# Constant matmuls on TensorE ahead of and inside an attention, in a four-block transformer kernel

## The chip, the cores and the metric

The kernel runs on one core of a Trainium2 chip. The metric is the device time of one execution in microseconds; a kernel is timed several times and the median counts. A profiled execution has a time of its own and a span, from its first to its last recorded work.

## What is computed

The input `x` is 4 x 256 tokens of width 256, with a context of 4 x 256 tokens of width 64. Four blocks follow each other, each `x = x + tanh(gate) * block(layernorm(x))`:

```
x = x + tanh(g_xattn[0]) * xattn0(layernorm(x), ctx)   # sim = (p kv) kv^T, layernorm, softmax
x = x + tanh(g_ffn[0])   * moe0(layernorm(x))          # 32 experts, top 4, and 16 shared chunks
x = x + tanh(g_xattn[1]) * attention(layernorm(x), ctx, ctx)   # 32 query heads, 8 kv heads, head width 8
x = x + tanh(g_ffn[1])   * moe1(layernorm(x))          # 32 experts, top 6 of groups, and a shared one
```

All values are 32-bit floats. The change lies in the third block, the attention with 32 heads: for each batch of 256 tokens the scores of 256 queries and 256 keys per head, a softmax, and the product with the values.

## The kernel before, in words

One program with five instruction streams, written by hand: each engine has its own list of instructions, and semaphores tie them. TensorE's list (from line 703) sets the order of the matrix work; nothing is planned at run time but the expert of a block of tokens.

*The second block* sorts tokens into 63 blocks of 128 (`NBLK`) by an indirect DMA, runs each through its expert and chunk (`blocks`, lines 841 to 890), and stores the results. Then `gather(n)` on GpSimd fetches the four results of each of a tile's 128 tokens (semaphore `yk_in`), and `combine(n)` on VectorE (line 1389) adds them to `x` (semaphore `x_done[1]`, counted up once per tile of 128 tokens). ScalarE's copy of the last block's result counts up `y_saved` to `NBLK`.

*The attention* starts with tiles 0 and 1: layer normalisation on VectorE (`ln_stats`, `ln_apply`, semaphore `xn_ready`), `q_split` into a high and a low part (lines 1498 to 1501), then four `q_flip`: TensorE transposes four times each (line 707 is the helper that issues every transpose), and ScalarE copies the result to `qS` (`q_save`, line 636). Then work goes by *score units* and by *steps*:
- A score unit `s_mm(gs)` (line 1038) is two matmuls of 256 columns with 32 rows, into one of the PSUM banks 0 to 2. VectorE takes its row maxima (`unit_max`, line 1507, semaphore `max_done`), and unit gs waits for the maxima of unit gs - 3, whose bank it takes. There are 128 units. Eight units make a row of maxima; `max_flip` transposes it, VectorE negates it (line 1515), and a DMA of SyncE puts it beside the queries.
- A step (64 in all, 16 for each batch of 256 tokens) is, on TensorE: `st_mm(step)` (line 1064, four matmuls of 256 columns, scores the other way round with the maximum in them, banks 4 and 5); two score units ahead; `av_mm(step - 1)` (line 1084, eight instructions of 256 columns, the product with the values, into bank 6 or 7); and some transposes. `st_mm(step)` waits for the exponential of the step before (banks 4 and 5 are not doubled), and ScalarE's exponential (line 670) waits for `st_mm`.
- Every fourth step (step % 4 == 0) has a `max_flip`; step % 4 == 1 has ScalarE's `save_oq`, which copies bank 6 or 7 out; step % 4 == 2 has `o_flip` (four transposes), whose result VectorE adds to `x` (`add_o`). Steps 2, 3, 5, 7, 15, 17, 19, 21, 31, 33, 35 and 37 have a `q_flip` for a later tile as well, and ScalarE's `q_save` behind it. Steps 1, 6 and 22 have the `combine` of two more tiles on VectorE; units are only taken up to step 55. In the last 16 steps the routing of the fourth block runs in between.

Banks 6 and 7 are written in turn: the four steps of group q = step // 4 go to bank 6 + q % 2. Before attention these two banks belong to the transposes of the second block. `ones` is a 128 x 128 tile of 16-bit floats that only the dispatch of the second block reads.

*The fourth block* (`experts`, from line 898) follows on TensorE's list directly behind the last step.

Of the kernel before, what the change touches and what calls it, by code (L numbers as in the profile page):

```python
# [16 lines left out]
P = 128  # L17
# [3 lines left out]
NT = T // P  # L21
# [8 lines left out]
TOP0, TOP1, GROUPS, GTOP = 4, 6, 8, 4  # L30
# [7 lines left out]
NBLK = (T * TOP0 + E * (P - 1)) // P  # L38
# [15 lines left out]
def build(nc, x_d, ctx_d, ctxT_d, wkT_d, rows_d, router_d, ident_d, select_d, order_d, we_d, wc_d, w1_d, out_d, xs_d, ys_d,  # L54
          cw1_d):
    with ExitStack() as ctx:
        def sb(name, shape, dt=F32):
            return ctx.enter_context(nc.sbuf_tensor(name, shape, dt))

        def sem(name):  # L60
            return ctx.enter_context(nc.semaphore(name))

        psum = ctx.enter_context(nc.psum_tensor("psum", [P, 8, 512], F32))
        bank = [psum[:, i, :] for i in range(8)]
# [43 lines left out]
        ones = sb("ones", [P, P], BF16)  # L108
# [91 lines left out]
        var_ready, rstd_ready, xn_ready = sem("var_ready"), sem("rstd_ready"), sem("xn_ready")  # L200
# [19 lines left out]
        y_ready, y_saved, weight_ready = sem("y_ready"), sem("y_saved"), sem("weight_ready")  # L220
        y_out = [sem("y_out0"), sem("y_out1")]
        yk_in = [sem("yk_in%d" % i) for i in range(2)]
# [15 lines left out]
        x_done = [sem("x_done_A"), sem("x_done_B"), sem("x_done_D")]  # L238
# [464 lines left out]
        def _(pe):  # L703
            def flip(out, src, inc=None):

                n = src.shape[0]
                ins = pe.transpose(out, src, ident[0:n, 0:n])  # L707
                if inc is not None:
                    ins.then_inc(inc, 1)
# [99 lines left out]
            def logits_flip(h):  # L809
                pe.wait_ge(lgT_saved, h + 1)  # L810
                pe.wait_ge(lmax_ready, 1 + h)
                for n in range(4 * h, 4 * h + 4):
                    flip(bank[2][:, n * E:(n + 1) * E], cwT[:, n * P:(n + 1) * P],
                         logits_ready if n % 4 == 3 else None)
# [193 lines left out]
            def bank3_free():  # L1008

                pe.wait_ge(qT_saved, flips["q"])  # L1010
                if flips["m"]:
                    pe.wait_ge(mT_saved, flips["m"])
                if flips["o"]:
                    pe.wait_ge(ot_read, flips["o"])

            def q_flip(u):

                n, jh = u // 2, u % 2
                pe.wait_ge(qtok_ready, 3 * (n + 1))
                if u >= 4:  # L1020
                    bank3_free()
                elif u >= 2:
                    pe.wait_ge(qT_saved, u - 1)
                for jj in range(4):
                    src = q_tok[:, n % 2, 4 * jh + jj].rearrange("p g c -> p (g c)")
                    to = bank[QBANK[u] if u < 4 else 3]
                    flip(to[:, jj * P:(jj + 1) * P], src, qT_ready if jj == 3 else None)
                flips["q"] += 1

            def s_mm(gs):  # L1030

                b, jp, st, g = gs // 32, gs // 8 % 4, gs // 4 % 2, gs % 4
                pe.wait_ge(qT_saved, 2 * (2 * b + st + 1))
                if gs >= 3:
                    pe.wait_ge(max_done, gs - 2)
                for jj in range(2):
                    j = 2 * jp + jj
                    last = pe.matmul(bank[gs % 3][:, jj * S:(jj + 1) * S],  # L1038
                                     qS[32 * g:32 * g + 32, j, (2 * b + st) * P:(2 * b + st + 1) * P],
                                     kS[32 * g:32 * g + 32, j, b * S:(b + 1) * S], start=True, stop=True)  # L1040
                last.then_inc(s_ready, 1)

            def max_flip(mq):

                b, q = mq // 4, mq % 4
                pe.wait_ge(max_done, 8 * (mq + 1))
                bank3_free()
                for st in range(2):
                    flip(bank[3][0:QH, st * P:(st + 1) * P],
                         row_max[:, 2 * b + st, 2 * q:2 * q + 2].rearrange("p j g -> p (j g)"),  # L1050
                         mT_ready if st == 1 else None)
                flips["m"] += 1

            def st_mm(step):

                b, q, gp, tc = step // STEPS, step // 4 % 4, step // 2 % 2, step % 2
                if step % 4 == 0:
                    pe.wait_ge(mrow_in, 32 * (step // 4 + 1))
                if step:
                    pe.wait_ge(exp_done, step)  # L1060
                for jj in range(2):
                    for gi in range(2):
                        g, j = 2 * gp + gi, 2 * q + jj
                        last = pe.matmul(bank[4 + gi][:, jj * S:(jj + 1) * S],  # L1064
                                         kS[32 * g:32 * g + 32, j, b * S + tc * P:b * S + (tc + 1) * P],
                                         qS[32 * g:32 * g + 32, j, b * S:(b + 1) * S], start=True, stop=True)
                last.then_inc(st_ready, 1)
# [22 lines left out]
            def o_flip(qi):  # L1090

                pe.wait_ge(oq_saved, qi + 1)
                bank3_free()
                ot = bank[3].rearrange("p (s j h c) -> p s j h c", s=2, j=2, h=2)
                for st in range(2):
                    for gp in range(2):
                        flip(ot[:, st, :, gp], oq[:, qi % 2, gp * S + st * P:gp * S + (st + 1) * P],
                             ot_ready if st and gp else None)
                flips["o"] += 1

            for u in range(4):
                q_flip(u)
            for gs in range(8):
                s_mm(gs)
            max_flip(0)
            for gs in range(8, 15):
                s_mm(gs)
            st_mm(0)
            for gs in range(15, 16):
                s_mm(gs)  # L1110
            for step in range(NSTEP):
                b, k = step // STEPS, step % STEPS
                if step:
                    st_mm(step)
                ahead = 8 * (step // 4 + 2) + 2 * (step % 4)
                if ahead < 32 * NB:
                    s_mm(ahead)
                    s_mm(ahead + 1)
                if step >= 1:
                    av_mm(step - 1)  # L1120
                if step in QFLIP_AT:
                    q_flip(QFLIP_AT[step])
                if step % 4 == 0 and step // 4 + 1 < 4 * NB:
                    max_flip(step // 4 + 1)
                if step % 4 == 2 and step > 4:
                    o_flip(step // 4 - 1)
                if b == NB - 1 and k == D_FLIP:
                    x_flip(1, 0)
                if b == NB - 1 and k == D_LOGITS:
                    logits(0)  # L1130
                if b == NB - 1 and k == D_ROUTE:
                    logits_flip(0)
# [525 lines left out]
```

## Time and profile before

| | us |
|---|---|
| median of 3 timed runs | 723.37 |
| lowest, highest | 713.35, 725.28 |
| the profiled execution | 712.25 |
| its span | 710.4 |
| TensorE busy (matmuls) in it | 574.9 (81%) |
| VectorE busy | 423.5 (60%) |
| ScalarE busy | 216.5 (30%) |
| mean granted clock of TensorE | 0.863 of full |

PE is TensorE, PEld its weight loads, DVE VectorE, ACT ScalarE, POOL GpSimd, SP SyncE. Matmuls overlap in the records, and their ends are modelled, so the busy time of TensorE is not its work. PEclk is the granted clock: 1.0 is 2.4 GHz and 0.5 is 1.2 GHz; a value between is a mean over a stretch that had both.

### The profile page before, as it was taken

To read this page: it belongs to the slowest core of one execution; us is meant where nothing else is said; L and a number is where in the kernel's file an instruction comes from. 1 tells how busy PE (TensorE), PEld (TensorE's weight loads), DVE (VectorE), ACT (ScalarE), POOL (GpSimd) and SP (SyncE) were. 2 spreads that over 40 slices of the span, in tenths; PEclk is the share of its full clock that TensorE was granted. 3 is DMA by queue.
4 is the path that set the end of the run, shared out by engine and by line. 5 is a ranking of instruction groups with operands and counts; after the bars stand their busy time and mean duration, and the time that the engine had idled before them with its cause. 6 is when DMAs were issued, how large, how long until landed. Compare 5 with 4: busy or idle time off the path is not lost.

```text
span 710.4 us, 11375 instructions
## 1 busy us (share of the span) xinstructions
PE 574.9 (81%) x3663; PEld 447.8 (63%) x3663; DVE 423.5 (60%) x1037; ACT 216.5 (30%) x427; POOL 138.5 (19%) x132
## 2 busy tenths in 40 slices
PE   5846200999999999924779979886899999999997
PEld 3435100888888888813434435443679989899986
DVE  4772500233233323326877799977658888888887
ACT  2563100333333333311244647755411111111110
POOL 1120475000000000046233000011312222222220
PEclk9955555899999999975565889997889999999999
DMA  9999123232233323232012000000034444444442
GB/s 334 428 396 370 54 104 111 67 97 90 90 98 95 93 90 97 76 104 66 17 47 60 2 2 3 2 3 15 19 114 137 141 143 134 133 133 133 133 135 87
DMA packets 43875, 79.07 MB, mean 111 GB/s; under 512 B 5659, under 2 KB 32443, under 8 KB 43068
## 3 DMA queue, kind: packets, MB, share of 16 engines
q1 hardware_dynamic: 30876, 60.92, 25.4%
q10 hardware_dynamic: 9888, 9.24, 3.8%
q0 software_dynamic: 3072, 8.39, 3.7%
q8 instruction: 24, 0.39, 0.2%
q14 instruction: 15, 0.12, 0.1%
HBM read 56.51 MB, written 21.89 MB: 110 GB/s over the span
## 4 chain that ended last, share of the span: by engine, by line
PE 69%; DVE 14%; POOL 6%; ACT 4%; issue 4%; DMA 2%; SPq 0%; DVEq 0%; ACTq 0%
PE psum L947 13%; PE psum L919 13%; PE psum L707 10%; PE psum L868 8%; PE psum L861 6%; POOL xs_scratch L389 4%; PE psum L887 4%; PE psum L889 4%; PE psum L1084 3%; PE psum L1064 3%; DVE row_max L1507 2%; ACT ex L670 2%; DVE x L1389 2%; PE psum L1038 2%; DVE bn L1163 1%
## 5 line engine op out<-in xcount | busy, mean ns | idle before, releaser
L1507 DVE TENSOR_REDUCE row_max<-psum 128x2 f32<-128x512 f32 x128 | 81.4, 684 | 16.1 <-PE psum L1038 16.0
L670 ACT ACTIVATE ex<-psum 128x1024 f32<-128x1024 f32 x64 | 65.5, 1024 | 57.4 <-PE psum L1064 56.3
L367 POOL TENSOR_TENSOR w_lo<-w_raw,w_hi 128x512 fp32r<-128x512 f32 x34 | 53.2, 1565 | 150.4 <-ACT w_hi L512 150.4
L1368 DVE TENSOR_TENSOR act<-gated,psum 128x96 f32<-128x96 f32 x63 | 16.0, 255 | 92.7 <-ACT gated L611 92.7
L402 POOL DMA_INDIRECT yk<-ys_scratch,slot_of x32 | 31.4, 982 | 199.1 <-DMA ys_scratch<-yb 190.0
L1378 DVE COPY actT<-psum 128x256 f32<-128x256 f32 x63 | 26.8, 425 | 70.9 <-PE psum L707 70.9
L512 ACT ACTIVATE w_hi<-w_raw 128x512 fp32r<-128x512 f32 x34 | 21.5, 632 | 155.7 <-PE psum L947 155.7
L868 PE MATMUL psum<-w_c,xTb 128*128 x252 | 65.7, 384 | 0.0
L707 PE MATMUL psum<-ident,xg 128*128 128x128 f32 x126 | 24.6, 279 | 44.3 <-DMA xg<-xs_scratch 44.3
L1459 DVE SCALAR_TENSOR_TENSOR product<-psum,cwB 128x512 f32<-128x512 f32 x64 | 44.3, 692 | 19.0 <-PE psum L919 15.9
L707 PE MATMUL psum<-ident,k_tok 128*128 128x128 f32 x128 | 26.7, 367 | 34.9 <-DVE k_tok L1501 20.7
L861 PE MATMUL psum<-w_e,xTb 128*128 x252 | 54.1, 338 | 0.2 <-ACT xTb L603 0.2
L1038 PE MATMUL psum<-kS,qS 32*128 32x256 f32 x256 | 42.1, 355 | 14.8 <-DVE row_max L1507 14.4
L707 PEld LDWEIGHTS psum<-ident,xg 128*128 128x128 f32 x126 | 17.8, 142 | 51.0 <-issue 44.6
L1084 PE MATMUL psum<-ex,v 128*32 128x256 f32 x512 | 48.4, 456 | 0.5 <-ACT ex L670 0.5
L707 PEld LDWEIGHTS psum<-ident,k_tok 128*128 128x128 f32 x128 | 19.9, 188 | 45.1 <-DVE k_tok L1501 22.0
L611 ACT ACTIVATE gated<-psum 128x224 f32<-128x224 f32 x63 | 22.5, 357 | 84.5 <-PE psum L868 84.5
L947 PEld LDWEIGHTS psum<-w_hi,act_hi 128*128 128x128 f32 x272 | 42.3, 193 | 8.6 <-issue 2.5
L919 PE MATMUL psum<-xT_hi,w_hi 128*128 128x512 f32 x136 | 46.7, 425 | 1.0 <-POOL w_lo L367 1.0
L868 PEld LDWEIGHTS psum<-w_c,xTb 128*128 128x128 f32 x252 | 43.7, 193 | 3.3
L1466 DVE TENSOR_TENSOR act_lo<-product,act_hi 128x512 fp32r<-128x512 f32 x64 | 44.3, 693 | 2.2
L1461 DVE SCALAR_TENSOR_TENSOR product<-psum,product 128x512 f32<-128x512 f32 x64 | 44.3, 692 | 2.2
(197 smaller groups left out, 1135.9 us busy)
## 6 DMA issues: line engine op xcount, KB each, us to landing
cwB<-cw_scratch SPq DMA_DIRECT2D x31, 512.0 KB, 4.0
w_e<-in_we SPq DMA_DIRECT2D x4, 2560.0 KB, 22.8
w_raw<-in_w SPq DMA_DIRECT2D x34, 256.0 KB, 3.8
xs_scratch<-yb ACTq DMA_DIRECT2D x1, 8064.0 KB, 68.1
xg<-xs_scratch SPq DMA_DIRECT2D x63, 128.0 KB, 2.2
ys_scratch<-yb SPq DMA_DIRECT2D x63, 128.0 KB, 1.7
w_c<-in_wc SPq DMA_DIRECT2D x2, 3072.0 KB, 26.3
out_x<-x SPq DMA_DIRECT2D x4, 256.0 KB, 2.4
```

Of the source, the lines that this page charges most:

```text
L367: pool.tensor_tensor(w_lo[:, slot, :], w_raw[:, slot, :], w_hi[:, slot, :].bitcast(F32), ALU.subtract).then_inc(wlo_done, 1)
L670: sc.activation(ex[:, step % 3], psum[:, 4:6, :].rearrange("p g (j s) -> p (g j) s", j=2), ACT.Exp, scale=SCORE_SCALE).then_inc(exp_done, 1)
L707: ins = pe.transpose(out, src, ident[0:n, 0:n])
L861: pe.matmul(to, xTb[:, b % 2, k], w_e[:, bass.ds(e0 + 2 * INTER0 * k, 2 * INTER0)], start=(k == 0), stop=(k == KC - 1), skip_group_check=True)
L868: last = pe.matmul(to, xTb[:, b % 2, k], w_c[:, bass.ds(c0 + 2 * P * k, 2 * P)], start=(k == 0), stop=(k == KC - 1), skip_group_check=True)
L919: last = pe.matmul(bank[h], wp[:, slot, D + k * P:D + (k + 1) * P], xp[:, k, h * HALF:(h + 1) * HALF], start=(m == 0), stop=(m == 5))
L947: last = pe.matmul(bank[4 + n // 2][:, (n % 2) * D:(n % 2 + 1) * D], ap[:, h, tt * P:(tt + 1) * P], wp[:, slot, 0:D], start=first and n % ...
L1038: last = pe.matmul(bank[gs % 3][:, jj * S:(jj + 1) * S], qS[32 * g:32 * g + 32, j, (2 * b + st) * P:(2 * b + st + 1) * P], kS[32 * g:32 * ...
L1084: last = pe.matmul(bank[6 + qi % 2][at:at + QW, gp * S:(gp + 1) * S], v1[:, 2 * b + tc, 2 * q + jj], ex[:, step % 3, 2 * gi + jj, :], star ...
L1459: ve.scalar_tensor_tensor(gated, bank[h], 0.0, w, ALU.max, ALU.mult).then_inc(gated_done, 1)
L1461: ve.scalar_tensor_tensor(act, bank[h], 0.0, gated, ALU.max, ALU.mult).then_inc(act_done, 1)
L1507: ve.tensor_reduce(row_max[:, 2 * b + st, 2 * jp:2 * jp + 2, g], bank[gs % 3].rearrange("p (j t) -> p j t", j=2), AX.X, ALU.max).then_inc( ...
```

## The change

TensorE multiplies the tile `ones` by itself, 512 columns at a time, with weights of 128 x 128, into a PSUM bank that is free at that point; nobody reads the result. It does so at four places of its list:
- ahead of the first `q_flip`: it waits for the last block's result and for the gathers of tile 0, multiplies 16 times into bank 6, waits for `combine(0)`, multiplies 16 times more, and then waits for the first normalised tile;
- behind each of the score units 3 to 7, and behind each of 8 to 14, twice;
- in each step, between the score units and `av_mm(step - 1)`: once where step % 4 is 0 or 1, not at all at 2, twice at 3, into bank 6 or 7, whichever has been copied out.

That is 32 + 24 + 64 = 120 matmuls. No other engine's list changes.

```diff
--- before.py
+++ after.py
@@ -1098,13 +1098,27 @@
                              ot_ready if st and gp else None)
                 flips["o"] += 1
 
+            def keep_warm(count, into):
+
+                for _ in range(count):
+                    pe.matmul(bank[into], ones[:], ones[:].unsqueeze(1).broadcast_to([P, 4, P]), start=True, stop=True)
+
+            pe.wait_ge(y_saved, NBLK)
+            pe.wait_ge(yk_in[0], 16 * TOP0)
+            keep_warm(16, 6)
+            pe.wait_ge(x_done[1], 1)
+            keep_warm(16, 6)
+            pe.wait_ge(xn_ready, 2 * NT + 1)
             for u in range(4):
                 q_flip(u)
             for gs in range(8):
                 s_mm(gs)
+                if gs >= 3:
+                    keep_warm(2, 6)
             max_flip(0)
             for gs in range(8, 15):
                 s_mm(gs)
+                keep_warm(2, 6)
             st_mm(0)
             for gs in range(15, 16):
                 s_mm(gs)
@@ -1116,6 +1130,7 @@
                 if ahead < 32 * NB:
                     s_mm(ahead)
                     s_mm(ahead + 1)
+                keep_warm((1, 1, 0, 2)[step % 4], 6 + (step // 4 + (step % 4 > 1)) % 2)
                 if step >= 1:
                     av_mm(step - 1)
                 if step in QFLIP_AT:
```

## Rows read from the trace of the kernel before

**Rows 1.** The page's slices (40 equal ones, tenths of each), whole span.
```profile
PE   5846200999999999924779979886899999999997
...
PEclk9955555899999999975565889997889999999999
```

**Rows 2.** Table of 4-us stretches: engines' busy time, clock, DMA share, GB/s.
```profile
core 0: us, PE busy (x) PEld busy (x) DVE busy (x) ACT busy (x) POOL busy (x), PEclk, DMA share, GB/s
...
328.00:332.00 4.00, 3.81 (x22) 2.92 (x20) 0.58 (x3) 2.38 (x4) 3.09 (x4) 0.60 0.37 106
...
360.00:364.00 4.00, 3.81 (x36) 1.81 (x32) 2.58 (x4) 2.85 (x4) 0.82 (x1) 0.76 0.26 68
...
388.00:392.00 4.00, 4.00 (x28) 2.54 (x28) 2.07 (x5) 1.80 (x3) 0.00 (x0) 0.50 0.00 0
...
488.00:492.00 4.00, 3.00 (x9) 2.25 (x10) 3.72 (x12) 0.42 (x1) 1.26 (x1) 0.52 0.24 66
```

**Rows 3.** Timeline of attention's start: start, us, engine, line, operation, idle before.
```profile
316.13 2.05 DVE L1389 SCALAR_TENSOR_TENSOR x<-yk,weight_of,x 128x256 f32<-128x256 f32 x4 [9.68 <-DMA yk<-ys_scratch,slot_of]
...
327.61 3.76 PE L707 MATMUL psum<-ident,k_tok 128*128 128x128 f32 x16 [20.43 <-DVE k_tok L1501]
...
331.41 0.60 ACT L636 ACTIVATE qS<-psum 128x512 fp32r<-128x512 f32 x1 [0.18 <-PE psum L707]
...
331.84 4.88 DVE L1507 TENSOR_REDUCE row_max<-psum 128x2 f32<-128x512 f32 x8 [3.42 <-PE psum L1038]
```

**Rows 4.** Timeline of ScalarE, its exponentials in attention.
```profile
354.33 1.02 ACT L670 ACTIVATE ex<-psum 128x1024 f32<-128x1024 f32 x1
...
363.14 1.03 ACT L670 ACTIVATE ex<-psum 128x1024 f32<-128x1024 f32 x1
...
373.97 1.02 ACT L670 ACTIVATE ex<-psum 128x1024 f32<-128x1024 f32 x1 [6.30 <-PE psum L1064]
...
397.35 1.03 ACT L670 ACTIVATE ex<-psum 128x1024 f32<-128x1024 f32 x1
...
433.22 1.02 ACT L670 ACTIVATE ex<-psum 128x1024 f32<-128x1024 f32 x1 [0.60 <-PE psum L1064]
...
435.09 1.02 ACT L670 ACTIVATE ex<-psum 128x1024 f32<-128x1024 f32 x1
436.71 1.02 ACT L670 ACTIVATE ex<-psum 128x1024 f32<-128x1024 f32 x1 [0.59 <-PE psum L1064]
...
439.03 1.03 ACT L670 ACTIVATE ex<-psum 128x1024 f32<-128x1024 f32 x1
440.66 1.02 ACT L670 ACTIVATE ex<-psum 128x1024 f32<-128x1024 f32 x1 [0.59 <-PE psum L1064]
442.36 1.02 ACT L670 ACTIVATE ex<-psum 128x1024 f32<-128x1024 f32 x1 [0.68 <-PE psum L1064]
443.98 1.02 ACT L670 ACTIVATE ex<-psum 128x1024 f32<-128x1024 f32 x1 [0.59 <-PE psum L1064]
...
445.59 1.02 ACT L670 ACTIVATE ex<-psum 128x1024 f32<-128x1024 f32 x1
```

**Rows 5.** The page's group of weight loads; TensorE's timeline of 128x512 matmuls.
```profile
L947 PEld LDWEIGHTS psum<-w_hi,act_hi 128*128 128x128 f32 x272 | 42.3, 193 | 8.6 <-issue 2.5
...
515.79 1.06 PE L919 MATMUL psum<-xT_lo,w_hi 128*128 128x512 f32 x2
516.65 1.05 PE L919 MATMUL psum<-xT_hi,w_lo 128*128 128x512 f32 x2
...
522.81 0.62 PE L919 MATMUL psum<-xT_lo,w_hi 128*128 128x512 f32 x2
523.27 0.63 PE L919 MATMUL psum<-xT_hi,w_lo 128*128 128x512 f32 x2
```

**Rows 6.** Timeline of TensorE in steps 40 and 41.
```profile
442.49 0.64 PE L1084 MATMUL psum<-ex,v 128*32 128x256 f32 x8
...
443.44 0.39 PE L1064 MATMUL psum<-qS,kS 32*128 32x256 f32 x2
...
445.05 0.38 PE L1064 MATMUL psum<-qS,kS 32*128 32x256 f32 x2 [0.34 <-ACT ex L670]
```

## The prediction

> **What bounds the kernel now.** I read the page first, by slices. TensorE is busy in every slice from the eighth on, but its granted clock is not constant: 9 (tenths) through the dispatched experts, 7 in slice 18, then 5, 5, 6, 5, then 8, 8, then 9 in slices 25 to 27, 7, 8, 8 in 28 to 30, and 9 to the end [rows 1]. Slices 19 to 28 hold the second attention, which the change touches. A table of stretches says more [rows 2]: in 360 to 364 the clock comes back (0.76); in 388 to 392 it is half (0.50, 1.2 GHz) although TensorE is busy for all of the 4 us. So a half clock is not only a matter of an idle engine.
>
> Then the timeline around attention's start [rows 3]. TensorE waits 20.43 us for the first queries, which stand behind gathers and VectorE's work (combine(0) begins at 316.13). It then does 16 transposes in 3.76 us. In 328 to 332 the granted clock averages 0.60 [rows 2], so it rose near the end of those transposes. ScalarE's last copy of flipped queries starts at 331.41 and VectorE's first eight maxima start at 331.84 and take 4.88 us, 0.61 each, without a gap: from there to the first step VectorE sets the pace, not TensorE.
>
> Last, the exponentials of ScalarE, one per step, whose starts are the step's clock [rows 4]. Full clock (steps 35 to 42, 433.22 to 445.59): the intervals are 1.87, 1.62, 2.32, 1.63, 1.70, 1.62 and 1.61. Half clock: steps 9 to 18 start at 373.97 and 397.35, nine intervals of 23.38 us in all, 2.60 each; steps 3 to 6 start at 354.33 and 363.14, three intervals of 8.81. At half clock TensorE sets the pace; at full clock an exponential (1.02), the score matmuls and the wait between them do, with TensorE close behind.
>
> **The price of one constant matmul.** The trace before has none. The nearest rows are the experts' 128x512 matmuls of one pass with 128x128 weights: a pair starts 0.86 us before the next at half clock (515.79, 516.65) and 0.46 at full (522.81, 523.27) [rows 5]. So 0.43 and 0.23 us each.
> These matmuls use every row, each has a weight load of its own, the experts' loads of that size take 0.19 in the mean [rows 5], and they still start 0.23 apart: so the load is hidden under the matmul before, and I take 0.23. If it were not, the price would be 0.23 + 0.19 = 0.42; that is a rival below.
> The Trainium skill's "TensorE: Matmul & The Clock Gate", section "The mechanism", has the rule of that rival: a weight load overlaps matmuls under way only where the row groups differ. By it the sum below would be 725; by the rows it is 712, and the rows speak against the rule for this kind of matmul.
>
> **Part 1, 32 matmuls ahead of the queries.** The first 16 wait for the last block and for the first gathers, so they can begin at about 316.1, when combine(0) begins; the second 16 wait for combine(0), done at 318.2, long before the first 16 end. All at half clock: 32 x 0.43 = 13.8, to 329.9, 2.3 us later than the queries' 327.61. All at full: 7.4, to 323.5. I take 13 at half and 19 at full: 5.6 + 4.4 = 10, to 326.1, so nothing is delayed. The gain: the 16 transposes run at full clock and ScalarE's four copies of 0.60 stand back to back from the first flip (about 328.25), so the last one ends at 330.65 instead of 332.01: -1.35 us. Bounds -1.35 and +2.3.
>
> **Part 2, 24 matmuls among the first scores** (two behind each of 12 scores units). Hidden while VectorE's 0.61 per unit is the pace. Two cost 0.46 at full clock; the unit's own two matmuls of 256 columns cost half a 512-column one each, 0.23: 0.69 in all, 0.08 over VectorE. 12 x 0.08 = +1.0. At half clock it is 1.16 to 1.38 against 0.61: 12 x 0.55 = +6.6, or more. Bounds 0 and +6.6, +1.0 taken, as part 1 hands over a running engine. Parts 1 and 2: -0.35.
>
> **Part 3, four matmuls per four steps, 64 in all.** (a) Steps that already had full clock. At full clock a step whose number is a multiple of four (step 40) has matmuls without a break: attention's second product at 442.49, behind it the flip of the maxima, the next scores at 443.44, just when the exponential is over (442.36 + 1.02 = 443.38) [rows 4, 6]. A matmul more is 0.23 of delay; there are eight such steps before the last scores (20, 28 to 52): 1.84. In the next step (41) the score matmuls of 445.05 had waited 0.34 after TensorE was free: its one matmul is hidden. The third of four gets none. The last of four gets two, 0.46 against the same 0.34 of slack: 0.1 each, seven steps, 0.7. Where queries are flipped, the flip stands behind the added matmuls and ScalarE's copy of it stands ahead of the next exponential (the intervals 1.87 and 2.32): all is paid, 3 x 0.46 + 3 x 0.23 = 2.07. Sum +4.6; bounds 0 and 38 x 0.23 = +8.7.
> (b) Steps 9 to 17, at half clock before. With intervals of full clock from the same kinds of step (1.61, 1.63, 1.70, 1.62, 1.61, 1.63, 1.87, 1.62, 2.32) they come to 15.6, and with their matmuls (0.1 + 3 x 0.23 + 0.46) to 16.8, against 23.4: -6.6 if the clock is full throughout. If it stays half, nine matmuls cost up to 9 x 0.43 = +3.9. It can't be full from the start: combine(4) and (5) leave TensorE without work ahead of step 9, and one group of matmuls per step in program order doesn't fill that wait. The matmuls added are full-width work in a stretch where the engine was busy but at half clock. I take one third at half and two thirds at full: +1.3 - 4.4 = -3.1.
> (c) Steps 3 to 5: 8.81 against 5.81 + 0.92, -2.1 at best; +1.7 (4 x 0.43) at worst. In the same thirds: -0.8.
> (d) Behind attention: the clock is 0.52 in 488 to 492, at the first shared expert [rows 2]. Seven matmuls in the last eight steps, where no scores run ahead and TensorE waits for exponentials, may keep it full a little longer. I take -0.5; bounds -2 and 0.
>
> **Sum** against the profiled execution, 712.25 us (a span of 710.4): -0.35 + 4.6 - 3.1 - 0.8 - 0.5 = -0.15, so **712 us**. That execution is the fastest kind: the three timed runs are 713.35, 723.37 and 725.28, with a median 11 us above it. I read this spread as the clock's: a step takes 12.4/7 = 1.77 at full clock and 2.60 at half [rows 4], so an execution in which 13 more steps stay at half clock is 11 us longer. The trace of one execution can't show it. The change makes it less likely to miss one, so I take 712 for its median too, 1.6% below the median before. About 2% is what a measurement of this kernel tells from no change.
>
> **Rivals.**
> - *Forecast*, 712 (708 to 716), chance 0.42.
> - *The clock stays full wherever TensorE has work*: (b) and (c) at their best, (a) at 3.0, the end at -2: 712.25 - 0.35 - 2.1 - 6.6 + 3.0 - 2 = 704. For it: 360 to 364 shows that the same kinds of step have brought the clock back [rows 2], and the change adds to them. Against: the waits at the combines stay. 0.33.
> - *The spread is not the clock's* but that of the loads and of the gathers ahead of attention, which one profile can't show: then the change gives its small difference to a median of 723, 718 to 724. 0.13.
> - *The weight loads of the constants are not hidden*: 0.19 more for each matmul that is paid, 31 in (a), 13 in (b) and (c) and 24 in part 2: 68 x 0.19 = 13, so 725. Against: the rows at full clock [rows 5]. 0.04.
> - *The constants cost more than the clock they buy.* The place is the 12 score units and the flips: from the point where two constants and a unit take more than VectorE's 0.61, each unit is paid, and at half clock it is. If the added matmuls don't lift the clock: 712.25 + 2.3 + 6.6 + 3.9 + 1.7 + 8.7 = 735, slower than before. For it: 388 to 392, busy throughout at half clock. 0.08, half of it beyond 2%.
> - *It does nothing*: excluded, since 120 matmuls on an engine that the steps wait for move something, but the sum may well cancel; that is the forecast.
>
> **The numbers.** Range 703 to 724: it holds the forecast, the full clock and the spread from elsewhere, and leaves out the costly end and a little at the bottom. Faster by over 2% is below 708.9: the second case and 0.05 of the first, 0.38. Slower by over 2% is above 737.8: 0.04. Within 2%: 0.58.
>
> **What would show it.** Right: matmuls of 0.23 to 0.43 from 316 on with the clock up before 327; last copy of queries near 330.7; the first maxima still 0.61 to 0.69 apart; four steps at full clock near 6.9 us where there is no flip of queries, against 6.6; fewer us at half clock in 372 to 396. Wrong: first maxima 1.1 apart (half clock there), exponentials from step 9 still 2.6 or more apart, or steps 38 to 55 longer by over 0.3 each. The forecast fails most simply if the steps 9 to 17 take the clock at once, or never.

## The result and the profile after

| | before | after |
|---|---|---|
| median of 12 runs, us | 722.6 | 721.33 |
| lowest, highest | 707.17, 725.28 | 712.9, 729.04 |
| the profiled execution, its span | 712.25, 710.4 | 713.89, 712.1 |
| mean granted clock of the profiled execution | 0.863 | 0.892 |

After over before is 1.0135, with a 95% interval of 1.0086 to 1.0185: by this ratio the kernel is 1.35% slower, a change of under 2%. It leaves out executions over 1.5% above the fastest of their kernel, and so compares the four executions of before at 707 to 714 with ten of the twelve of after; the medians of all 12 are equal within 0.2%. Both readings are taken up below. Forecast were 712 and -1.6%.

The page of the changed kernel by slices. Where before had 7, 5, 5, 6, 5, 8, 8 in slices 18 to 24 [rows 1], it has 7, 9, 7, 7, 9, 8, 6:

```profile
PE   5755102999999999947779799996899999999997
...
PEclk9855555999999999979779869999889999999999
```

The clock was bought, and the span still did not fall. The table of 4-us stretches of the changed kernel (engines' busy time, clock, DMA share, GB/s) shows where:

```profile
core 0: us, PE busy (x) PEld busy (x) DVE busy (x) ACT busy (x) POOL busy (x), PEclk, DMA share, GB/s
316.00:320.00 4.00, 4.00 (x20) 1.75 (x18) 3.00 (x6) 0.00 (x0) 1.70 (x3) 0.96 0.04 15
348.00:352.00 4.00, 3.56 (x20) 2.16 (x22) 3.32 (x9) 0.60 (x1) 3.20 (x4) 0.50 0.17 46
376.00:380.00 4.00, 4.00 (x44) 1.86 (x42) 3.71 (x8) 2.23 (x3) 3.09 (x4) 1.00 0.36 102
388.00:392.00 4.00, 3.59 (x43) 1.92 (x41) 3.85 (x10) 3.03 (x4) 0.00 (x0) 1.00 0.03 6
412.00:416.00 4.00, 4.00 (x29) 2.19 (x27) 2.43 (x6) 1.68 (x2) 0.00 (x0) 0.50 0.00 0
...
488.00:492.00 4.00, 2.16 (x22) 0.73 (x20) 3.72 (x16) 1.94 (x3) 1.22 (x1) 1.00 0.00 0
```

In 316 to 320 the clock is up (0.96), as intended, where before it came up only in 328 to 332. In 376 to 380 and 388 to 392 it is full; before it was half in both, with TensorE busy for all of the 4 us [rows 2 for the second]. But in 348 to 352 and 412 to 416 it is half: these stretches lie behind the waits for the combines of steps 1 and 22, and there the constants run at half clock too. In 488 to 492 it is full, 0.52 before.

**Attention's start.** Timeline of the changed kernel (start, us, engine, line, operation, idle before):

```profile
312.01 9.17 PE L1104 MATMUL psum<-ones 128*128 128x512 bf16 x32 [9.16 <-DMA yk<-ys_scratch,slot_of]
...
323.41 1.07 PE L707 MATMUL psum<-ident,k_tok 128*128 128x128 f32 x8 [2.23 <-DVE k_tok L1516]
...
325.48 1.09 ACT L636 ACTIVATE qS<-psum 128x512 fp32r<-128x512 f32 x2 [0.32 <-PE psum L707]
```

The 32 constants take 9.17 us (10 were forecast), from 312.01 on; the first flips take 1.07 for eight, and ScalarE's last pair of copies ends at 326.57. Counted from ScalarE's copy of the last expert block (302.89, before 307.22) that is 23.7 against 24.8 before [rows 3]: -1.1, forecast -1.35.

**The score units.** TensorE's timeline, then VectorE's, of two units:

```profile
330.12 0.51 PE L1038 MATMUL psum<-kS,qS 32*128 32x256 f32 x2
330.55 0.60 PE L1104 MATMUL psum<-ones 128*128 128x512 bf16 x2
331.09 0.29 PEld L1038 LDWEIGHTS psum<-kS,qS 32*128 32x128 f32 x2 [0.42 <-issue]
331.09 0.50 PE L1038 MATMUL psum<-kS,qS 32*128 32x256 f32 x2
```

```profile
330.66 0.69 DVE L1522 TENSOR_REDUCE row_max<-psum 128x2 f32<-128x512 f32 x1 [0.28 <-PE psum L1038]
331.62 0.69 DVE L1522 TENSOR_REDUCE row_max<-psum 128x2 f32<-128x512 f32 x1 [0.27 <-PE psum L1038]
```

Unit to constants 0.43, constants to the next unit 0.54: 0.97 from unit to unit, and VectorE, which took 0.61 for each and never waited [rows 3], now waits for every one (0.28 and 0.27). The forecast had 0.69. The weight loads of the next unit begin only at 331.09, together with its matmuls and 0.54 behind the first constant.

**The steps.** ScalarE's exponentials, first and last of steps 3 to 6 and of 9 to 18, then steps 35 to 42, which had full clock before as well:

```profile
352.09 1.02 ACT L670 ACTIVATE ex<-psum 128x1024 f32<-128x1024 f32 x1
...
362.51 1.03 ACT L670 ACTIVATE ex<-psum 128x1024 f32<-128x1024 f32 x1
...
373.39 1.02 ACT L670 ACTIVATE ex<-psum 128x1024 f32<-128x1024 f32 x1 [5.82 <-PE psum L1064]
...
390.54 1.03 ACT L670 ACTIVATE ex<-psum 128x1024 f32<-128x1024 f32 x1
```

```profile
433.42 1.02 ACT L670 ACTIVATE ex<-psum 128x1024 f32<-128x1024 f32 x1 [0.59 <-PE psum L1064]
...
435.84 1.02 ACT L670 ACTIVATE ex<-psum 128x1024 f32<-128x1024 f32 x1
437.65 1.02 ACT L670 ACTIVATE ex<-psum 128x1024 f32<-128x1024 f32 x1 [0.79 <-PE psum L1064]
...
440.11 1.03 ACT L670 ACTIVATE ex<-psum 128x1024 f32<-128x1024 f32 x1
441.74 1.02 ACT L670 ACTIVATE ex<-psum 128x1024 f32<-128x1024 f32 x1 [0.59 <-PE psum L1064]
443.51 1.02 ACT L670 ACTIVATE ex<-psum 128x1024 f32<-128x1024 f32 x1 [0.75 <-PE psum L1064]
445.45 1.02 ACT L670 ACTIVATE ex<-psum 128x1024 f32<-128x1024 f32 x1 [0.92 <-PE psum L1064]
...
447.07 1.02 ACT L670 ACTIVATE ex<-psum 128x1024 f32<-128x1024 f32 x1
```

Steps 3 to 6 take 10.42 (8.81 before), steps 9 to 18 take 17.15 (23.38 before) [rows 4]. The intervals of steps 35 to 41 are 2.42, 1.81, 2.46, 1.63, 1.77, 1.94 and 1.62; before 1.87, 1.62, 2.32, 1.63, 1.70, 1.62 and 1.61 [rows 4]. In step 40 TensorE is again without a break, with the constant in between:

```profile
443.70 0.39 PE L1104 MATMUL psum<-ones 128*128 128x512 bf16 x1
444.02 0.64 PE L1084 MATMUL psum<-ex,v 128*32 128x256 f32 x8
444.59 0.38 PE L707 MATMUL psum<-ident,row_max 128*8 128x128 f32 x2
444.91 0.38 PE L1064 MATMUL psum<-qS,kS 32*128 32x256 f32 x2
```

The constant of 443.70 pushes the second product to 444.02, the flip of the maxima to 444.59 and the next scores to 444.91, 0.38 behind the end of the exponential (443.51 + 1.02 = 444.53). Before, they started 0.06 behind it [rows 6].

**Where the time went.** To compare traces, each is measured from the start of ScalarE's copy of the last expert block. In the first column stands that start; then the time to the first exponential, the stretches between exponentials (by step number), the time from the last exponential to the end, and the sum of all stretches. Each line is one trace; the names are those of the experiments below.

| kernel | last copy at | to step 0 | 0-9 | 9-18 | 18-29 | 29-56 | 56-63 | behind | sum |
|---|---|---|---|---|---|---|---|---|---|
| before | 307.2 | 34.4 | 32.4 | 23.4 | 25.0 | 47.8 | 15.4 | 224.9 | 403.2 |
| before, second (e7) | 305.8 | 34.7 | 32.7 | 23.8 | 31.7 | 52.2 | 16.0 | 222.8 | 413.9 |
| before, third (e12) | 302.5 | 34.3 | 32.3 | 23.4 | 25.0 | 49.1 | 16.1 | 222.0 | 402.3 |
| after | 302.9 | 37.1 | 33.4 | 17.2 | 31.1 | 51.2 | 14.9 | 224.3 | 409.2 |
| after, second (e10) | 302.2 | 45.5 | 31.8 | 17.4 | 27.0 | 51.2 | 14.9 | 221.4 | 409.1 |
| e1, part 1 | 302.7 | 33.2 | 33.4 | 23.3 | 28.0 | 47.9 | 18.6 | 221.2 | 405.7 |
| e2, part 2 | 305.5 | 47.3 | 31.6 | 23.4 | 25.0 | 48.9 | 16.2 | 222.1 | 414.6 |
| e3, part 3 | 305.5 | 34.8 | 34.3 | 17.2 | 31.1 | 51.2 | 14.9 | 224.4 | 407.9 |
| e4, parts 1 and 3 | 305.9 | 34.0 | 35.2 | 17.2 | 31.1 | 51.2 | 14.9 | 224.2 | 407.8 |
| e8, part 1, part 3 in 9-17 | 310.4 | 33.2 | 33.4 | 17.3 | 28.0 | 52.4 | 17.7 | 225.7 | 407.8 |
| e5, part 1, part 2 with 32 rows | 310.8 | 35.6 | 32.4 | 23.7 | 31.7 | 52.2 | 15.9 | 224.3 | 415.8 |
| e6, fills of 12 | 308.2 | 34.4 | 27.4 | 23.8 | 27.0 | 53.0 | 17.2 | 222.5 | 405.4 |
| e11, fills of 12, 18, 18 | 306.6 | 34.0 | 27.4 | 16.2 | 24.0 | 47.8 | 17.7 | 224.2 | 391.3 |
| e9, these and some steps | 302.1 | 33.2 | 27.4 | 17.4 | 24.4 | 49.2 | 17.1 | 222.7 | 391.5 |

Between the first trace of before and the first of after: +2.7 to the first exponential, +1.0 up to step 9, -6.2 in 9 to 18, +6.1 in 18 to 29, +3.4 in 29 to 56, -0.5 and -0.6 behind: +6.0 in all. The profiled execution of after hides 4.3 of it, since its last expert block ended that much earlier. The firmest number of the table is the column 9-18: 17.2 to 17.4 in the six traces of after, e3, e4, e8, e9 and e10, whose constants stand in these steps, and 23.3 to 23.8 in the seven that have neither them nor a whole fill (before three times, e1, e2, e5, e6).

### The profile page after: what moved, and what is told of

Read it like the earlier page. It is cut to its first block, busy times and chain, and to the rows that moved or that the text cites. A ratio compares the mean times of both kernels' runs of the same rounds, so it can differ in the third digit from the quotient of the medians.

```text
span 712.1 us, 11617 instructions
## 1 busy us (share of the span) xinstructions
PE 593.9 (83%) x3783; PEld 447.4 (63%) x3783; DVE 424.9 (60%) x1037; ACT 216.6 (30%) x427; POOL 138.6 (19%) x132
## 4 chain that ended last, share of the span: by engine, by line
PE 72%; DVE 13%; POOL 5%; issue 3%; ACT 3%; DMA 2%; SPq 0%; DVEq 0%; ACTq 0%
PE psum L947 13%; PE psum L919 13%; PE psum L707 9%; PE psum L868 8%; PE psum L861 6%; POOL xs_scratch L389 4%; PE psum L887 4%; PE psum L889 4%; PE psum L1084 4%; PE psum L1064 3%; PE psum L1104 3%; PE psum L1038 2%; DVE x L1404 2%; DVE row_max L1522 1%; DMA router<-in_router 1%
## 5 line engine op out<-in xcount | busy, mean ns | idle before, releaser
L1383 DVE TENSOR_TENSOR act<-gated,psum 128x96 f32<-128x96 f32 x63 | 16.1, 255 | 92.4 <-ACT gated L611 92.4
L402 POOL DMA_INDIRECT yk<-ys_scratch,slot_of x32 | 31.6, 988 | 198.8 <-DMA ys_scratch<-yb 189.7
L707 PE MATMUL psum<-ident,xg 128*128 128x128 f32 x126 | 24.8, 279 | 43.8 <-DMA xg<-xs_scratch 43.8
L1038 PE MATMUL psum<-kS,qS 32*128 32x256 f32 x256 | 38.5, 329 | 13.6 <-DVE row_max L1522 13.6
L707 PEld LDWEIGHTS psum<-ident,xg 128*128 128x128 f32 x126 | 17.7, 143 | 50.9 <-issue 44.1
L1104 PE MATMUL psum<-ones 128*128 128x512 bf16 x120 | 41.0, 426 | 9.2 <-DMA yk<-ys_scratch,slot_of 9.2
L1084 PE MATMUL psum<-ex,v 128*32 128x256 f32 x512 | 45.5, 430 | 0.0
L947 PE MATMUL psum<-w_hi,act_hi 128*128 128x256 f32 x272 | 44.5, 287 | 0.6 <-DVE act_hi L1479 0.6
```

The source lines that it names most:

```text
L947: last = pe.matmul(bank[4 + n // 2][:, (n % 2) * D:(n % 2 + 1) * D], ap[:, h, tt * P:(tt + 1) * P], wp[:, slot, 0:D], start=first and n % ...
L1038: last = pe.matmul(bank[gs % 3][:, jj * S:(jj + 1) * S], qS[32 * g:32 * g + 32, j, (2 * b + st) * P:(2 * b + st + 1) * P], kS[32 * g:32 * ...
L1084: last = pe.matmul(bank[6 + qi % 2][at:at + QW, gp * S:(gp + 1) * S], v1[:, 2 * b + tc, 2 * q + jj], ex[:, step % 3, 2 * gi + jj, :], star ...
L1104: pe.matmul(bank[into], ones[:], ones[:].unsqueeze(1).broadcast_to([P, 4, P]), start=True, stop=True)
```

## The experiments

Theory A: the loss is made of constants that are paid, at the score units above all, and attention's clock is what moves the whole time from one execution to the next. Rivals: the constants ahead or in the steps are themselves the loss; or the spread is made ahead of attention.

**e1, part 1 alone.**

```diff
+            pe.wait_ge(y_saved, NBLK)
+            pe.wait_ge(yk_in[0], 16 * TOP0)
+            keep_warm(16, 6)
+            pe.wait_ge(x_done[1], 1)
+            keep_warm(16, 6)
+            pe.wait_ge(xn_ready, 2 * NT + 1)
```

> Only part 1, the 32 matmuls ahead of the queries. All stretches are measured from the start of ScalarE's copy of the last block's result (before: 307.22 to the first exponential 34.4, to the last exponential 178.3, to the end 403.2; after: 37.1, 184.9, 409.2). Theory A (the loss is made of matmuls that are paid, in the score units above all): part 1 alone is free and gives what it gave in the changed kernel, the first exponential at 33.0 to 33.5, and the rest as before, to the end 400 to 403. Theory B (the constants ahead are themselves the loss, since they leave the clock in another phase for what follows): to the end 405 or more. If the whole times of this kernel spread over 10 us as those of before and after do, while the stretch from the last block on varies by under 3 us, the spread is made ahead of the blocks and is not attention's clock.

Measured: median 715.92 of 4 beside 713.5 of 7 of the kernel before, ratio 1.0078 (0.999 to 1.0166). No difference is shown by the times. To the first exponential 33.2, as A has it. To the end 405.7, as B has it, but the +2.5 does not stand near the constants: it is +1.0 up to step 9, +3.0 in steps 18 to 29 and +3.2 in 56 to 63, less 3.7 behind them, in steps whose instructions are those of before. Part 1 gives 1.1 us where it stands; the rest of attention differs in which stretches have half clock, as it does between two traces of before (e7).

**e2, part 2 alone.**

```diff
             for gs in range(8):
                 s_mm(gs)
+                if gs >= 3:
+                    keep_warm(2, 6)
             max_flip(0)
             for gs in range(8, 15):
                 s_mm(gs)
+                keep_warm(2, 6)
```

> Only part 2, two constants behind each of 12 score units. Theory A: each of these units takes 0.97 us as in the changed kernel if the clock is full, and 1.3 to 1.5 if it is half, against 0.61 without them: the first exponential at 38.3 or later, +4 to +9, and nearly all of that is still there at the end. Theory B (VectorE's pace hides them as long as the clock is full, and the changed kernel lost elsewhere): first exponential at 35.5 or earlier.

Measured: median 722.28 beside 713.5, ratio 1.018 (1.0119 to 1.0241), the only one of the three parts whose interval lies above one. To the first exponential 47.3, +12.9, as A has it. TensorE's timeline, at half clock:

```profile
343.52 0.79 PE L1038 MATMUL psum<-kS,qS 32*128 32x256 f32 x2
344.25 1.03 PE L1104 MATMUL psum<-ones 128*128 128x512 bf16 x2
345.21 0.79 PE L1038 MATMUL psum<-kS,qS 32*128 32x256 f32 x2
```

0.73 + 0.96 = 1.69 for a unit, even more than A's 1.3 to 1.5. The 24 constants did not lift the clock there in this trace, and 11.4 of the 12.9 us are still there at the end (414.6 against 403.2).

**e3, part 3 alone.**

```diff
                     s_mm(ahead + 1)
+                keep_warm((1, 1, 0, 2)[step % 4], 6 + (step // 4 + (step % 4 > 1)) % 2)
```

> Only part 3, four constants per four steps. Theory A: first exponential as before (34.4); four steps at full clock without flips of queries 7.1 against 6.65 before; steps 9 to 18 near 17 if the clock has come back there and 27 if not; the sum of both signs leaves the end within 3 us of before. Theory B (the steps' constants are what makes the kernel slower): the end at 406 or later.

Measured: median 715.76 beside 713.5, ratio 1.0065 (0.9979 to 1.015). Steps 9 to 18 take 17.2; the end is at 407.9, 4.7 above the first trace of before and 6.0 below the second. By its number B holds (406 or later) and A's bound of 3 us is missed; but B compares with a kernel that has two ends itself, and the ratio shows no loss.

**e4, parts 1 and 3.** The changed kernel without part 2's lines.

> The change without part 2 (parts 1 and 3). Theory A: the first exponential at 33.0 to 33.5, four us ahead of the changed kernel, and the whole 4 us below it: the end at 405 against 409.2, if the clock is kept in the same stretches. Theory B: part 2 is hidden or is given back at the first combine, where VectorE sets the pace: the end at 408 or more.

Measured: median 710.45 beside 713.5, ratio 1.0014 (0.993 to 1.0099). First exponential at 34.0, 3.2 ahead of the changed kernel (A: 4); the end at 407.8, close to B's 408 and not A's 405. Part 2 is therefore worth 1.4 of the 6.0 us in the trace of after: steps 0 to 9, with the combine in them, take 35.2 here and 33.4 after, which gives 1.8 back, as B had it. Of the shares of the result this is the one that depends most on the execution: alone, in e2, part 2 still costs 11.4 at the end.

**e5, part 2 with constants of 32 rows.** Parts 1 and 2, with at the units

```diff
+                r = 96
                 for _ in range(count):
-                    pe.matmul(bank[into], ones[:], ones[:].unsqueeze(1).broadcast_to([P, 4, P]), start=True, stop=True)
+                    pe.matmul(bank[into], ones[r:r + 32, :], ones[r:r + 32, :].unsqueeze(1).broadcast_to([32, 4, P]),
+                              start=True, stop=True)
```

> Parts 1 and 2, but the constants behind the score units take only rows 96 to 127 of the tile, 32 rows like the units themselves, with the same 512 columns and 128 weight columns. In the changed kernel a unit of parts 1 and 2 took 0.97 us at full clock: 0.43 from the unit to its constants, 0.54 from the constants to the next unit. Theory A (the weight loads of two neighbours can't overlap when one uses all rows): with three of four units in other rows than the constants, the period falls to VectorE's 0.61 to 0.69 for these, and the first exponential comes near 34 from the last block's copy instead of 37. Theory B (it is the streaming of 2 x 512 columns and the drain behind it): the period stays above 0.9. If the clock falls to half here, the periods say nothing and only the order of the loads does.

Measured, TensorE's timeline while the clock was full:

```profile
335.43 0.60 PE L1105 MATMUL psum<-ones 32*128 32x512 bf16 x2
335.68 0.18 PEld L1038 LDWEIGHTS psum<-kS,qS 32*128 32x128 f32 x1
335.71 0.35 PE L1038 MATMUL psum<-kS,qS 32*128 32x256 f32 x1
335.87 0.37 PE L1105 MATMUL psum<-ones 32*128 32x512 bf16 x1
...
336.31 0.35 PE L1038 MATMUL psum<-kS,qS 32*128 32x256 f32 x1
```

A unit's pair of constants starts 0.44 behind the last one's (335.43, 335.87), the unit's matmuls run beside them, and the units start 0.60 apart (335.71, 336.31), VectorE's pace: the 0.97 is gone, with the same count of columns. The unit's weight load begins 0.25 behind the first constant (335.68) and no longer 0.54. For the period A holds and B falls, though on the first four of these units alone: from 337.1 on the clock was half, and the first exponential came at 35.6 (A: 34). What the trace does not separate is whether the weight loads or the matmuls themselves make the difference; both overlap once the rows differ. One execution, 728.41, the end at 415.8.

**e6, fills of the waits.** Part 1, and nothing else of the change but

```diff
                     s_mm(ahead)
+                    keep_warm({2: 12, 8: 12, 24: 12}.get(step, 0), 6 + (step // 4) % 2)
                     s_mm(ahead + 1)
```

> Part 1, no constants at units, none in each step; instead 12 constants between the two score units of steps 2, 8 and 24, just where TensorE stands still for 4.1 us behind a combine. Theory A (the clock is lost in these three waits, and steps 3 to 6, 9 to 18 and 25 to 29 run at half clock for it): the clock stays full behind each, the three stretches fall from 8.8, 23.4 and 6.7 to 9.7 us to 5.8, 15.6 and 6.6, and from the last block to the end it is 403.2 - 1.1 - 3.0 - 7.8 = 391, some 1.6% below before. Theory B (the constants come too early or too late in the wait, or attention's own matmuls don't keep the clock): the clock is lost all the same and the end stays at 402 or more; if a fill runs at half clock it takes 5.2 us against a wait of 4.1 and adds 1 us.

The fill of step 2 overwrites bank 6, which holds a partial product of attention; the time of the instructions is not touched by that. Measured: median 712.69 of 4 beside 713.32 (715.33, 710.05, 718.42 and 692.79; the trace is of the first). Steps 0 to 9 take 27.4 instead of 32.4 (3 to 6: 5.8), as A has it, but 9 to 18 take 23.8, as B has it. TensorE's timeline of the fill of step 8, and the stretches around it:

```profile
363.94 2.76 PE L1104 MATMUL psum<-ones 128*128 128x512 bf16 x12
368.13 0.48 PE L1038 MATMUL psum<-kS,qS 32*128 32x256 f32 x2 [1.43 <-DVE row_max L1519]
```

```profile
364.00:368.00 4.00, 2.70 (x13) 1.03 (x12) 3.79 (x12) 0.90 (x1) 0.53 (x1) 1.00 0.00 0
368.00:372.00 4.00, 3.79 (x36) 1.97 (x36) 3.98 (x9) 1.60 (x3) 3.12 (x4) 0.72 0.23 67
372.00:376.00 4.00, 4.00 (x30) 2.04 (x28) 2.65 (x6) 1.83 (x2) 2.86 (x4) 0.50 0.38 102
```

The fill ends at 366.70; the unit behind it waits 1.43 us more for VectorE; and the clock falls in 368 to 372 and is half in 372 to 376. Not every execution lost it so: the one of 692.79 is 17 to 26 us shorter than the other three and shorter than all of e9 with its fuller fills, so it seems to have kept the clock. It was not traced.

**e11, the same with 18 constants in steps 8 and 24** (and the fill of step 2 in bank 7).

```diff
-                    keep_warm({2: 12, 8: 12, 24: 12}.get(step, 0), 6 + (step // 4) % 2)
+                    keep_warm({2: 12, 8: 18, 24: 18}.get(step, 0), 7 if step == 2 else 6)
```

> The same fills (12, 18, 18) with part 1 and no constants in the steps. With fills of 12, which left 1.4 to 1.6 us of each wait empty, the clock fell right behind the second and third. Theory A (the rest of the wait made it fall): with 18 it stays full behind steps 8 and 24, steps 9 to 18 take 16 and 25 to 29 take 6.7. Theory B (attention's own steps behind the wait are too thin to hold it): it falls within 4 us all the same and 9 to 18 takes 20 or more.

```profile
362.00 4.06 PE L1104 MATMUL psum<-ones 128*128 128x512 bf16 x18
366.18 0.46 PE L1038 MATMUL psum<-kS,qS 32*128 32x256 f32 x2
```

```profile
364.00:368.00 4.00, 3.87 (x34) 1.68 (x36) 3.90 (x11) 0.00 (x0) 1.98 (x3) 1.00 0.00 0
368.00:372.00 4.00, 3.48 (x40) 2.00 (x44) 3.91 (x10) 2.87 (x4) 3.09 (x4) 1.00 0.37 107
372.00:376.00 4.00, 3.33 (x42) 1.47 (x34) 3.83 (x8) 2.72 (x4) 3.09 (x4) 1.00 0.41 113
```

The fill now takes 4.06 us and the unit starts 0.12 behind it, with no wait; the clock stays full. Steps 9 to 18 take 16.2, 18 to 29 take 24.0, and the end is at 391.3: A. One execution, 699.74. One trace beside one trace does not show that the last third of the wait made the difference, since e6 had an execution as fast; e9, with the same fills, is the test of it.

**e7 and e12, the kernel before, twice more.** No edit.

> The kernel before once more, for a second trace of it. If the spread of its whole times (706.8 to 725.3) is made ahead of the last block, the stretch from there to the end is 403.2 within 1 us, and the last block's copy stands elsewhere than at 307.2. If it is attention's clock, that stretch moves by several us, with the steps 3 to 29 or the first steps of the fourth block.

> The kernel before, a third trace: from the last block's copy to the end 403 or 414, or between, with the whole difference in steps 6 to 56 and the first steps of the fourth block; if it is all ahead of the last block's copy, the spread is not attention's.

Measured: 721.47 and 706.58. The stretch from the last block's copy to the end is 413.9 and 402.3. The stretches of e7:

```profile
388.00:392.00 4.00, 4.00 (x30) 2.23 (x30) 1.90 (x4) 2.32 (x3) 0.00 (x0) 0.50 0.00 0
420.00:424.00 4.00, 3.97 (x28) 2.55 (x28) 2.58 (x6) 1.64 (x3) 0.00 (x0) 0.50 0.00 1
436.00:440.00 4.00, 4.00 (x35) 1.90 (x34) 2.18 (x4) 2.14 (x3) 0.00 (x0) 0.50 0.02 4
```

By its records TensorE is busy throughout these stretches and has half the clock. From step 9 to about 440 it was full only ahead of the wait for the combines of step 22 (1.00 in 408 to 412), where the first trace of before had it from 396 to 410 and from 417 on, the intervals of [rows 4] from step 35 on among them. The difference of the two, 10.7, is 6.7 in steps 18 to 29 and 4.4 in 29 to 56. So in these three traces attention's clock separates 721 from 712 and 707, and the place of the last block's copy (307.2, 305.8, 302.5; 302.1 to 310.8 over all traces) makes the rest.

**e8, part 1 and part 3 in steps 9 to 17 alone.**

```diff
-                keep_warm((1, 1, 0, 2)[step % 4], 6 + (step // 4 + (step % 4 > 1)) % 2)
+                keep_warm((1, 1, 0, 2)[step % 4] if 8 < step < 18 else 0, 6 + (step // 4 + (step % 4 > 1)) % 2)
```

> Parts 1 and 3, with part 3 in steps 9 to 17 alone (nine constants of 64). Theory A (part 3 gains in these steps because its constants bring the clock back, and is paid everywhere else): steps 9 to 18 at 17.2 as in all kernels with part 3, steps 3 to 6, 18 to 24 and 29 to 56 as before (8.8, 10.8, 47.8), so the end at 403.2 - 1.1 - 6.2 = 396. Theory B (the clock came back in 9 to 18 for what the earlier steps' constants did): steps 9 to 18 stay near 23.

Measured: 9 to 18 in 17.3: these nine constants bring the clock back themselves, A. But the end is at 407.8, not 396: the clock was lost again at the combine of step 22, and 18 to 29 and 29 to 56 take 28.0 and 52.4. The median is 720.6 of 4, the lowest 706.43.

**e9, fills, and part 3 in steps 9 to 17 and 25 to 31.** e11 with

```diff
+                if 9 <= step < 18 or 25 <= step < 32:
+                    keep_warm((1, 1, 0, 2)[step % 4], 6 + (step // 4 + (step % 4 > 1)) % 2)
```

> Part 1; constants in the three waits behind the combines (12 in step 2, 18 in steps 8 and 24, so that they last 4.1 us at full clock, nearly the whole wait); and the constants of part 3 only in steps 9 to 17 and 25 to 31, where the clock has to be held or brought back; none at the score units, none from step 32 on. Theory (constants pay where TensorE would stand still or is at half clock, and cost 0.13 us each where it has full clock): from the last block's copy 33.2 to the first exponential, steps 3 to 6 in 5.8, 9 to 18 in 17.2 or less, 25 to 29 in 7 to 8, 29 to 56 in 48.5, to the end 388 to 394, against 403.2 and 413.9 in the two traces of before and 409.2 of the changed kernel; the median about 2% below before. Rival (the fill starves or delays what follows it): 9 to 18 above 20 or the end at 402 or more.

Measured: median **698.62** of 6 (695.45 to 704.15), beside 721.71 of 10 of the kernel before (706.65 to 724.87). Ratio 0.9863 (0.9781 to 0.9944) against the executions of before at 706 to 714 alone; against its median in this series 3.2% less, and 2.1% less than the medians of 713.3 and 713.5 that before had in the two other series. The end is at 391.5. Its slowest execution, 704.15, is below the fastest of before (706.58) and of the changed kernel (712.9), and the spread of 18 us has become 9. With fills of 18 all six executions and e11's one stay under 705; with fills of 12 one of four does. Beside e11 its constants in the steps bring nothing in this trace (9 to 18 and 29 to 56 are 1.2 and 1.4 longer); whether they are worth having in others was not measured.

**e10, the changed kernel once more.** No edit.

> The changed kernel once more, for a second trace. The two traces of before end 403.2 and 413.9 behind the last block's copy. Theory A (the change removes most of attention's dependence on when the clock falls): 409 within 2 us. Theory B (it has states as far apart as before has): outside 405 to 413.

Measured: 713.12, and to the end 409.1, A's number, but not for A's reason:

```profile
316.00:320.00 4.00, 4.00 (x20) 1.83 (x19) 3.76 (x9) 0.00 (x0) 0.92 (x1) 1.00 0.00 0
320.00:324.00 4.00, 1.82 (x10) 1.40 (x8) 2.44 (x9) 0.24 (x1) 3.07 (x4) 0.81 0.11 33
328.00:332.00 4.00, 4.00 (x14) 1.65 (x14) 2.48 (x4) 0.00 (x0) 2.50 (x3) 0.66 0.39 110
336.00:340.00 4.00, 4.00 (x10) 1.26 (x8) 1.92 (x3) 0.00 (x0) 0.00 (x0) 0.50 0.01 2
```

The constants ahead end at 320.45; in 320 to 324 TensorE is busy for 1.82 us of 4 and the clock falls (0.81); it comes back at the end of the flips, is lost a second time among the first units with constants (0.66 in 328 to 332), and the other units run at half clock. TensorE's wait ahead of the flips is 2.18 us here and was 2.23 in the first trace, which kept the clock: the wait alone doesn't explain the fall. The first exponential comes at 45.5, 8.4 later than in the first trace, and the steps up to 29 give back 5.7 (1.6 and 4.1) and the last stretch 2.9. Two executions with one sum, made differently.

## Why the prediction was wrong

- **Part 1** was right: 9.17 us against 10, the gain -1.1 against -1.35. The step "as part 1 hands over a running engine" held in one of two traces: in e10 the clock was half during the flips, and half again from the second unit with constants on.
- **Part 2 was the step that failed first**: "Two cost 0.46 at full clock; the unit's own two matmuls ... 0.23: 0.69 in all". It is 0.97 at full clock, 0.54 and 0.43, and 1.69 at half, above the forecast's 1.16 to 1.38. The stretch from the last copy of queries to the first exponential went from 9.6 to 13.45 in the trace of after (+3.9, forecast +1.0) and to 20.8 in e10 (+11.2). At the end of the kernel 1.4 us of part 2 is left by e4, 11.4 by e2. The price of 0.23 came from rows in which equal matmuls of all rows follow each other; here the neighbours have 32 rows. The rival "the weight loads are not hidden" may have the mechanism for this place. By the Trainium skill's "TensorE: Matmul & The Clock Gate", section "The mechanism", loads overlap only where the row groups differ. The trace agrees here: the unit's load begins 0.54 behind the first full-row constant, and in e5, where the rows differ, 0.25 behind it, and the 0.97 is gone. That the load alone costs it is not shown, as in e5 the matmuls overlap as well. Constants behind constants don't follow the rule: 18 of them took 4.06 us in e11, 0.23 each.
- **Part 3 (a)** was right in sum: forecast +4.6 for steps 18 to 55; +1.1 in 18 to 24 and +3.5 in 29 to 56 make 4.5. By kind it is 0.2 to 0.3 in the steps of four, 0.55 where a query flip stands behind two constants, 0.14 behind one, and 0.07 in the last of four.
- **Part 3 (b)**, -3.1, was mis-sized: -6.2. The clock is full in 376 to 380, a step or two behind the wait, not after a third of the stretch. e3, e4, e8 and e10 repeat it.
- **Part 3 (c)**, -0.8, had the wrong sign: +1.6 (+1.7 and +2.1 in e3 and e4), as the constants run at half clock there. In e10, where the clock came back at about 363, it was -0.4.
- **Missing from the sum**: steps 25 to 29, behind the combines of step 22. Forecast were 0.1 and 0.23 for steps 27 and 28 at full clock; measured are 11.4 us against 6.7 (+4.7), with the clock half in 412 to 416; e3 and e4 have the same 11.4, e10 7.3. e1, which has no constants in any step, lost 3.0 there too (9.7), and so did e5, e7 and e8; the first and third trace of before and e2 did not. So 3.0 of it comes in kernels without constants there as well, and the other 1.7 is the price of four constants at half clock, 0.43 each. The forecast had taken one profile's stretch of full clock for the rule.
- **Part 3 (d)**, -0.5: -0.6 behind attention and -0.5 in its last steps.
- **The sum.** Of the 6.2 us between the forecast's -0.15 and the measured +6.0, the way to the first exponential makes 3.1, steps 0 to 9 1.8 and steps 24 to 29 about 5; steps 9 to 18 and what lies behind step 56 came out 3.7 better than forecast.
- **The median.** That before's spread is in good part attention's clock fits e7 and e12. The step "the change makes it less likely to miss one, so I take 712 for its median too" failed. The changed kernel does not keep what the best execution had: its two traces end at 409.2 and 409.1, between the 402 to 403 and the 414 of before. It gives up 6 to 7 us against two traces of before and wins 5 against the third. That fits a ratio above one against the executions of 707 to 714 and equal medians. It is not shown for the usual execution of the changed kernel: both traces are of its faster ones (713.9 and 713.1, with a last copy at 302.9 and 302.2), and neither is near its median of 721.3. Its whole times spread over 16 us; the last copy's place, 302 to 311 over all traces, may explain up to 9 of them.
- **The costly rival** had its place and its point right (two constants and a unit above VectorE's 0.61), but not that it is paid beside a clock that rises elsewhere.

## What to carry to other kernels

Constant matmuls are worth having where TensorE stands still, and as many as fill the wait: a version with 96, of which 80 stand in waits, took 3.2% off the median of its series (1.4% against the fastest executions of before), while 120, of which 88 stand in busy stretches, took nothing. With waits filled to two thirds three executions of four took 710 to 718 us; with fuller fills all seven took 695 to 704. Price such a matmul from its own neighbours, not from a row of equal ones, and before sizing a gain of the clock take several profiles of the kernel before: the one at hand took 712 us, another of the same kernel 721.

## What was not expected of the hardware

- By its records TensorE can be busy almost without a break for 20 us (3.9 us or more of every 4) and stay at 1.2 GHz (e7, 420 to 440), in the same steps that keep 2.4 GHz once they have it (29 to 56 in 47.8 us).
- Behind 2.76 us of constants and a remaining wait of 1.43 us the clock fell in the trace of e6; with 4.06 us and no wait it stayed in e11. Waits of 2.23 and 2.18 us ahead of the flips kept it in one trace of the changed kernel and lost it in the other.
- A unit of two 256-column matmuls of 32 rows between full-row constants takes 0.43 us at 2.4 GHz and 0.73 at 1.2; beside constants of 32 other rows at 2.4 GHz the units start 0.60 apart, VectorE's pace, and each pair of constants takes 0.44.
